# Graph attention network on one core: the first eight iterations of the schedule written out in another order

## The diff under test

Iterations 0 to 7 are written out on every engine, where 0 to 2 were, and the loops begin at `u = 8`. No instruction is added or taken away, apart from waits: it is the order of each engine's stream that changes. On TensorE `shift_through_w1(0)` goes ahead of `scores(2)` and of the first `aggregate`, where it was behind it, and `aggregate(1, 0)` goes ahead of the first `hidden`. On SyncE the third unit's input goes behind the first weight load, and `load_w1(1)` and `load_w1(2)` come earlier. On ScalarE `split_w1_high(1)` and on VectorE `row_max(3)`, `make_mask(4)` and the dot products of units 4 and on come later. At the loop's old start the dot products were five units ahead of `hidden` after iteration 2; now they come there over eight iterations. Some explicit waits of GpSimd are dropped.

```diff
@@ SyncE
             load_adj(1)
-            load_x(2)
             load_columns()
             load_w1(0)
+            load_adj(2)
+            load_x(2)
+            transpose_p_high(0)
             store_mask(0)
-            transpose_p_high(0)
-            load_adj(2)
+            store_mask(1)
             transpose_p_low(0)
+            load_w1(1)
+            load_w1(2)
+            transpose_p_high(1)
             load_x(3)
...
-            for u in range(3, U + 1):
+            for u in range(8, U + 1):
                 step(u)
@@ TensorE
             scores(0)
             columns()
             scores(1)
+            shift_through_w1(0)
             scores(2)
+            pe.wait_ge(s_b1, 1)
             aggregate(0, 0)
             aggregate(0, 1)
             pe.wait_ge(s_y, T * 1)
-            shift_through_w1(0)
-            pe.wait_ge(s_y, T * 1)
             shift_through_w1(1)
-            scores(3)
             pe.wait_ge(s_b1, 1)
             pe.wait_ge(s_y, T * 1)
             shift_through_w1(2)
+            scores(3)
+            pe.wait_ge(s_b1, 3)
+            aggregate(1, 0)
             pe.wait_ge(s_whi, 1)
             pe.wait_ge(s_w1lo, KD)
             hidden(0, 0)
-            pe.wait_ge(s_b1, 3)
-            aggregate(1, 0)
+            aggregate(1, 1)
             hidden(0, 1)
-            aggregate(1, 1)
             hidden(0, 2)
-            scores(4)
-            hidden(0, 3)
             pe.wait_ge(s_whi, 2)
             pe.wait_ge(s_w2lo, 1)
             project(0, 0)
+            hidden(0, 3)
+            project(0, 1)
             hidden(0, 4)
...
-            for u in range(3, U):
+            for u in range(8, U):
@@ ScalarE
-            x_high(0)
             leaky(0)
             exps(0)
             p_high(0)
+            x_high(0)
+            split_w1_high(0)
             leaky(1)
             exps(1)
             p_high(1)
             x_high(1)
-            split_w1_high(0)
             normalise1(0)
             n_high(0)
             split_w2_high(0)
             leaky(2)
             exps(2)
             p_high(2)
-            split_w1_high(1)
-            leaky(3)
             act.wait_ge(s_b1, 1)
             gelu(0, 0)
...
@@ VectorE
             negative_max(0)
+            node_dots(1, 1)
+            columns()
             make_mask(1)
-            node_dots(1, 1)
             node_dots(1, 0)
             p_low(0)
+            row_max(1)
+            node_dots(2, 1)
+            add_bias(0)
+            row_bias(1)
             denominator(0)
-            node_dots(2, 1)
-            row_bias(1)
-            row_max(1)
-            columns()
+            negative_max(1)
+            node_dots(2, 0)
             make_mask(2)
-            node_dots(2, 0)
-            negative_max(1)
-            row_bias(2)
-            node_dots(3, 1)
+            split_w1_low(0, 0)
+            denominator(1)
             residual(0, 0)
             residual(0, 1)
             layer_norm1_stats(0)
+            row_max(2)
+            p_low(1)
+            split_w1_low(0, 1)
+            row_bias(2)
+            node_dots(3, 1)
+            negative_max(2)
+            add_bias(1)
             node_dots(3, 0)
...
@@ GpSimd
-            pool.wait_ge(s_dots, 20)
             x_low(0)
             x_low(1)
-            pool.wait_ge(s_y, 4)
             rstd(0, 0)
-            pool.wait_ge(s_bias, 3)
             split_w2_low(0)
...
```

More of the change, by code:

```diff
@@ L348, in _ @@
+            transpose_n_high(0)
             load_adj(3)
[L349 to L353, removed]
+            transpose_n_low(0)
+            load_rows()
+            load_x(4)
+            transpose_p_high(2)
+            load_adj(4)
+            load_w2(1)
+            transpose_p_low(2)
+            load_adj(5)
+            transpose_n_high(1)
             store_mask(2)
-            transpose_p_low(1)
+            load_x(5)
@@ new lines, in _ @@
+            transpose_n_high(5)
+            load_x(11)
+            load_adj(9)
+            transpose_n_low(5)
+            transpose_p_high(7)
+            transpose_p_low(7)
+            load_adj(10)
+            transpose_n_high(6)
+            transpose_p_high(8)
+            load_adj(11)
+            transpose_n_low(6)
+            transpose_p_low(8)
+            transpose_n_high(7)
+            load_x(12)
+            load_x(13)
+            transpose_n_low(7)
+            load_adj(12)
@@ L391, in step @@
+            store_mask(9)
+            store_mask(10)
+            transpose_p_high(9)
+            transpose_p_low(9)
+            store_mask(11)
+            transpose_n_high(8)
+            transpose_n_low(8)
+            transpose_p_high(10)
+            store_mask(12)
+            load_adj(13)
+            transpose_p_low(10)
             def step(u):
@@ L513, in _ @@
             project(0, 0)
+            hidden(0, 3)
+            project(0, 1)
             hidden(0, 4)
-            project(0, 1)
+            project(0, 2)
             hidden(0, 5)
-            project(0, 2)
-            aggregate(2, 0)
[L519 to L523, removed]
+            project(0, 3)
+            hidden(0, 6)
+            scores(4)
+            hidden(0, 7)
+            project(0, 4)
+            aggregate(2, 0)
             project(0, 5)
             hidden(1, 0)
+            aggregate(2, 1)
+            hidden(1, 1)
             project(0, 6)
-            hidden(1, 1)
+            hidden(1, 2)
             project(0, 7)
-            hidden(1, 2)
+            hidden(1, 3)
             scores(5)
-            hidden(1, 3)
             project(1, 0)
@@ L534, in _ @@
             hidden(1, 4)
-            aggregate(3, 1)
             project(1, 1)
@@ L538, in _ @@
             project(1, 2)
+            aggregate(3, 1)
             hidden(1, 6)
@@ L547, in _ @@
             hidden(2, 2)
+            project(1, 7)
+            hidden(2, 3)
             scores(6)
-            project(1, 7)
+            project(2, 0)
             aggregate(4, 0)
-            hidden(2, 3)
-            project(2, 0)
             hidden(2, 4)
+            aggregate(4, 1)
             project(2, 1)
@@ L561, in _ @@
             project(2, 4)
+            hidden(3, 0)
+            project(2, 5)
+            hidden(3, 1)
+            project(2, 6)
+            hidden(3, 2)
+            project(2, 7)
+            aggregate(5, 0)
+            hidden(3, 3)
+            aggregate(5, 1)
+            hidden(3, 4)
+            project(3, 0)
+            hidden(3, 5)
+            project(3, 1)
+            hidden(3, 6)
+            project(3, 2)
+            scores(7)
+            project(3, 3)
+            hidden(3, 7)
@@ new lines, in _ @@
+            project(3, 4)
+            hidden(4, 0)
+            project(3, 5)
+            hidden(4, 1)
+            project(3, 6)
+            hidden(4, 2)
+            project(3, 7)
+            scores(8)
+            hidden(4, 3)
+            project(4, 0)
+            aggregate(6, 0)
+            hidden(4, 4)
+            project(4, 1)
+            hidden(4, 5)
+            aggregate(6, 1)
+            project(4, 2)
+            hidden(4, 6)
+            project(4, 3)
+            hidden(4, 7)
@@ new lines, in _ @@
+            project(4, 4)
+            hidden(5, 0)
+            project(4, 5)
+            scores(9)
+            hidden(5, 1)
+            project(4, 6)
+            hidden(5, 2)
+            project(4, 7)
+            hidden(5, 3)
+            aggregate(7, 0)
+            project(5, 0)
+            hidden(5, 4)
+            project(5, 1)
+            aggregate(7, 1)
+            hidden(5, 5)
+            project(5, 2)
+            hidden(5, 6)
+            project(5, 3)
+            hidden(5, 7)
@@ new lines, in _ @@
+            project(5, 4)
+            hidden(6, 0)
+            project(5, 5)
+            hidden(6, 1)
+            project(5, 6)
+            hidden(6, 2)
+            project(5, 7)
+            hidden(6, 3)
+            scores(10)
+            project(6, 0)
+            hidden(6, 4)
+            project(6, 1)
+            aggregate(8, 0)
+            project(6, 2)
+            hidden(6, 5)
+            aggregate(8, 1)
+            hidden(6, 6)
+            project(6, 3)
+            hidden(6, 7)
@@ new lines, in _ @@
+            project(6, 4)
+            hidden(7, 0)
+            project(6, 5)
+            hidden(7, 1)
+            project(6, 6)
+            scores(11)
+            project(6, 7)
+            hidden(7, 2)
+            hidden(7, 3)
+            project(7, 0)
+            hidden(7, 4)
+            aggregate(9, 0)
+            project(7, 1)
+            hidden(7, 5)
+            aggregate(9, 1)
+            project(7, 2)
+            hidden(7, 6)
+            project(7, 3)
+            hidden(7, 7)
@@ L563, in iteration @@
+            project(7, 4)
             def iteration(u, agg_, front):
@@ L762, in _ @@
             g_high(2, 4)
-            split_w1_high(2)
[L764 to L771, removed]
+            x_high(5)
```

(341 more changed lines are left out.)

169 lines of the change are left out of this document (69 added, 100 removed).

## The computation

```python
mask = adjacency_matrix.astype(jnp.float32) + jnp.eye(n, dtype=jnp.float32) > 0
x = node_features
for l in range(attn_w.shape[0]):
    si = x @ attn_w[l, :d]
    sj = x @ attn_w[l, d:]
    scores = si[:, :, None] + sj[:, None, :] + attn_b[l]
    scores = jnp.where(scores >= 0, scores, 0.2 * scores)
    scores = jnp.where(mask, scores, -jnp.inf)
    attn = jax.nn.softmax(scores, axis=-1)
    agg = jnp.einsum('bij,bjd->bid', attn, x)
    h = layernorm(x + agg, g1[l], beta1[l])
    ff = jax.nn.gelu(h @ W1[l] + b1[l], approximate=False) @ W2[l] + b2[l]
    x = layernorm(h + ff, g2[l], beta2[l])
...
x = _layernorm(x + _L0_gnn_ref(x, adj, ...), axis=-1)
```

## The kernel as it stood

| | |
|---|---|
| time, median of 3 | 1218.19 us (1217.36 to 1218.4) |
| the profiled execution's own time | 1218.05 us, span 1216.3 us |
| TensorE busy | 1174.3 us, 97% of the span |
| ScalarE busy | 1020.2 us, 84% |
| VectorE busy | 998.8 us, 82% |
| GpSimd busy | 858.8 us, 71% |
| chain that ended last | TensorE 93% of the span |
| weight load (1,024 KB), issue to landing | median 8.3 us, 6 loads |
| mean granted TensorE clock | 0.987 of full speed |

### Profiler output for the unedited kernel

One profiled execution on the slowest core, in us unless ns is written; L12 is line 12 of the kernel. 1 busy time (PEld: TensorE's weight loads), 2 busy tenths in 40 slices (PEclk: granted clock), 3 DMA queues, 4 the chain that ended last, 5 costly groups with the idle time before them and its releaser, 6 DMA issues.

```text
span 1216.3 us, 25146 instructions
## 1 busy us (share of the span) xinstructions
PE 1174.3 (97%) x8353; PEld 830.1 (68%) x8353; DVE 998.8 (82%) x3326; ACT 1020.2 (84%) x1846; POOL 858.8 (71%) x882
## 2 busy tenths in 40 slices
PE   2999999999999999999999999999999999999994
PEld 1867676767777676767677776767676777767663
DVE  6789888988888787788878887877888888887655
ACT  3799888888888888888888888888999999999663
POOL 1466776676676667666665766676788989997876
PEclk9699999999999999999999999999999999999998
DMA  7874643444232223433222223332343455444421
GB/s 243 236 184 96 159 94 79 105 122 88 53 62 53 54 59 63 55 53 61 53 53 53 62 53 53 59 62 57 81 102 88 104 106 96 87 107 99 108 60 64
DMA packets 248750, 107.17 MB, mean 88 GB/s; under 512 B 204936, under 2 KB 240812, under 8 KB 248620
## 3 DMA queue, kind: packets, MB, share of 16 engines
q1 hardware_dynamic: 248620, 105.57, 39.4%
HBM read 42.62 MB, written 12.58 MB: 45 GB/s over the span
## 4 chain that ended last, share of the span: by engine, by line
PE 93%; DMA 2%; DVE 2%; ACT 1%; POOL 1%; issue 1%; SPq 1%; ACTq 0%; DVEq 0%; POOLq 0%
PE f_bank L467 40%; PE f_bank L455 40%; PE xb L442 10%; PE s_bank L428 2%; PE xb L482 1%; DMA pt_lo<-p_lo 1%; DMA stage<-in_adj 1%; POOL x_store L1217 0%; ACT e L621 0%; DVE bs L919 0%; SPq L287 0%; DVE mask L849 0%; DVE ty L868 0%; POOL stage L1217 0%; POOL rs L1206 0%
## 5 line engine op out<-in xcount | busy, mean ns | idle before, releaser
L467 PE MATMUL f_bank<-w_hi,g_hi 128*128 128x256 bf16 x1532 | 417.6, 273 | 1.4 <-DVE g_lo L940 0.9
L467 PE MATMUL f_bank<-w_hi,g_lo 128*128 128x256 bf16 x1532 | 417.6, 273 | 0.0
L467 PE MATMUL f_bank<-w_lo,g_hi 128*128 128x256 bf16 x1532 | 417.6, 273 | 0.0
L940 DVE TENSOR_TENSOR g_lo<-f_bank,g_hi 128x512 bf16<-128x512 f32 x384 | 261.6, 682 | 84.5 <-ACT g_hi L663 83.8
L655 ACT ACTIVATE f_bank<-f_bank,cols 128x512 f32<-128x512 f32 x384 | 252.5, 658 | 92.6 <-PE f_bank L455 91.8
L455 PE MATMUL f_bank<-nt_hi,w_hi 128*128 128x512 f16 x768 | 291.6, 380 | 0.3 <-issue 0.3
L455 PE MATMUL f_bank<-nt_lo,w_hi 128*128 128x512 f16 x768 | 291.6, 380 | 0.0
L455 PE MATMUL f_bank<-nt_hi,w_lo 128*128 128x512 f16 x768 | 291.6, 380 | 0.0
L663 ACT ACTIVATE g_hi<-f_bank 128x512 bf16<-128x512 f32 x384 | 227.2, 592 | 55.4 <-PE f_bank L467 52.6
L1217 POOL TENSOR_TENSOR x_store<-x_store,g_row 128x512 f32<-128x512 f32 x94 | 157.7, 1698 | 128.0 <-DVE x_store L951 128.0
L467 PEld LDWEIGHTS f_bank<-w_hi,g_hi 128*128 128x128 bf16 x1532 | 149.8, 98 | 57.2 <-issue 2.9
(11 more groups left out here) (85 smaller groups left out, 1989.7 us busy)
## 6 DMA issues: line engine op xcount, KB each, us to landing
x_store<-in_x SPq DMA_DIRECT2D x16, 512.0 KB, 4.4
stage<-in_adj SPq DMA_DIRECT2D x16, 512.0 KB, 5.3
mask<-mask_store SPq DMA_DIRECT2D x32, 256.0 KB, 2.9
stage<-in_x SPq DMA_DIRECT2D x16, 512.0 KB, 3.9
out<-stage SPq DMA_DIRECT2D x15, 512.0 KB, 3.2
x_store<-in_L_gnn_W SPq DMA_DIRECT2D x6, 1024.0 KB, 8.3
mask_store<-mask SPq DMA_DIRECT2D x16, 256.0 KB, 2.8
pt_hi<-p_hi SPq DMA_TRANSPOSE x48, 3.1
```

The costliest lines, as they stand in the source:

```text
L467: mm = pe.matmul(f2_bank[:, t, :], a[q % 3][:, t * P:(t + 1) * P], b[:, l, c, :], start=(c == 0 and i == 0 and t % 2 == 0), stop=(c == FC ...
L940: dve.tensor_tensor(g_lo[q % 3][:], f1_bank[q % NB1][:], g_hi[q % 3][:], ALU.subtract)\
```

## Expected

The prediction took TensorE to bound the kernel, with only its idle time in the first 165 us to gain. Its terms, 5.5 - 0.5 + 1.2 = 6.2 us, gave 1212.0 us, range 1207.0 to 1217.5 us.

## On the chip

New time over old: 0.9959, so close to no change.

The changed kernel takes 1214.57 us (median of 13; 1213.51 to 1216.22) against 1218.88 us for the kernel before, measured beside it. The ratio is 0.9959, with a 95% interval of 0.9950 to 0.9968: 4 to 5 us faster. The profiled execution took 1215.14 us.

What follows compares the result with a forecast made beforehand.

Steps and rivals of the forecast that it cites:

- TensorE bounds the kernel: Whole kernel: TensorE is busy 1033.73 of 1036.00 us from 165 to 1201 us, so only earlier work can move the end.
- The early shift: Head: 32 first-layer shift matmuls through W1 run in TensorE's idle time before the first aggregate, bringing what follows 5.5 us sooner.
- late layer norm data: Head, before hidden: 0.5 us taken off because VectorE's low half, already late, is moved forward little.
- Half of the later idle time: From 125 to 165 us: 1.2 us of TensorE's 2.4 us idle time saved, as VectorE has less to do early.
- The strongest rival: Five more iterations, VectorE 90% busy: new order makes a 1 to 2 us wait in each; 1222 us; chance of slower 0.11.
- The sum: Whole kernel: 5.5 - 0.5 + 1.2 = 6.2 us gained, giving 1212.0 us.
- the later term: From 125 to 165 us: 1.2 us of TensorE's idle time counted as saved through leads that grow by single steps.
- The direction: Whole kernel: faster, chance 0.77, against 0.12 for no change and 0.11 for slower.

## Afterwards

### Why the time fell by 4 us, and where the prediction was right and wrong

The main cause, outright: the kernel became faster because 32 one-column matmuls, the shift of the first layer through W1, were moved from behind the first aggregate into a stretch where TensorE was idle. With these alone put back behind the aggregate, the kernel took 1220.14 us, 0.9998 of the kernel before, against 0.9959 for the change: 4.8 us, the whole gain. The other moves brought TensorE ahead in the head as well, by 3.76 us with these matmuls put back, but that was lost again behind it: without the early shift the sum of unit 8 came 1.42 us later than before. It became faster by 4 us rather than by 7 or more because GpSimd and VectorE got in each other's way in the written-out iterations. With five waits put back that hold GpSimd's low halves until VectorE's dot products are done, the kernel took 1207.78 us, 0.9904; some 1.4 us of that difference stood in its trace ahead of the first of the waits.

- **TensorE bounds the kernel, and only its first 165 us can move the end.** Right for the gain, which was made in the head; from unit 8 on the two traces lie 3.09 us apart and stay so. Wrong for the loss: the longest new wait, 2.41 us, ended at 175.98 us with half clock behind it, in a stretch (165 to 1201 us) in which the kernel before idled for 2.27 us in all.
- **The early shift is worth 5.5 us, of which 0.5 is lost to late layer norm data: 5.0 us.** Right in mechanism and near in size. The 32 matmuls ran from 16.02 to 22.85 us, ahead of the aggregate at 24.62 us, as forecast, though they took 6.83 us there and not 5.5. Put back alone they cost 4.8 us in time; in the traces TensorE came to the end of the third hidden product 3.90 us later with them put back (54.96 against 51.06 us). TensorE did not wait for late layer norm data: the aggregate of unit 1, moved ahead, filled the time.
- **Nothing else of the order was priced in the head.** That is a step which the prediction missed, both ways. By the third hidden product the lead was 7.66 us, not 5.0: 3.76 us of it were there with the shift put back. In part it was the clock: the first dense products ran at 2.4 GHz from about 46.3 us (a matmul of 512 columns took 0.38 us there), where before they still took 0.63 us at 50.25 us, which is about 1.12 us. With one trace each, and the same head at that mark between 49.01 and 51.98 us in five other traces, the split is rough. On the other side, the lead pays only if VectorE then reaches its first `g_lo`, the low half of the hidden product, in time. With the eight dot products of unit 4 put back ahead of it, TensorE waited 7.8 us for it, in part because the input of unit 4 landed only at 52.70 us, and the kernel took 1222.47 us, 1.0013 of the kernel before. With the new head on the old iterations 0 to 2 it took 1219.14 us, 0.9994: the lead was there, and was spent on waits of 1.6 us for dot products and 3.9 us for `g_lo`. Moving those dot products later there didn't help (1220.72 us), since the next wait, for GpSimd behind late rows, took their place; which of the remaining moves let the lead through was not separated.
- **Half of the later idle time, 1.2 us, is saved.** Wrong in sign. Between 125 and 165 us, the stretch meant, idle time did fall, from 2.43 to 0.55 us. But from the third hidden product to 401 us TensorE idled 2.01 us more than before, and lost 1.68 us more at half clock. The prediction reckoned with less work for VectorE and didn't ask what GpSimd, freed of its waits, would run against.
- **The strongest rival: new waits of 1 to 2 us in each of five iterations.** The kind was right, the size not: one wait of 2.41 us and several of 0.2 to 1.2 us. In all 4.57 us were given back, not enough to turn the gain.
- **The sum, 1212.0 us; measured 1214.57.** That it lies close is in part luck: the head gave 2.7 us more than forecast, and the later term had the wrong sign, 4.57 us lost where 1.2 us were to be saved. The direction rested on the early shift, which the runs bear out.

How the two engines get in each other's way can be read from the trace. Four VectorE instructions of 0.40 us, each with one tensor input and two scalars per row, took 4.88 us together while GpSimd ran half-tiles of 1.15 to 1.31 us back to back: each of the four ended 0.15 us after a GpSimd half-tile did, so each waited for one. VectorE dot products with two inputs from SBUF took 1.37 us instead of 0.42 beside GpSimd's low halves, as here in the changed kernel:

```profile
196.80 1.37 DVE L1079 SCALAR_TENSOR_TENSOR junk<-x_store,attn_row 128x256 f32<-128x256 f32 x1
```

```profile
196.50 2.68 POOL L1574 TENSOR_TENSOR x_lo<-x_store,x_hi 128x512 bf16<-128x512 f32 x2 [0.36 <-ACT x_hi L767]
```

With the three GpSimd pieces cut to an eighth of their columns and VectorE untouched, the four took 1.38 us and the kernel 1210.48 us, 0.9921. The Trainium skill, SBUF — State Buffer, section Who interferes with whom, says that a `tensor_scalar`, as the four are, can enter a mode in which it takes a pair of ports that VectorE shares with GpSimd, that in this mode whoever issues first has the pair for the whole instruction while "the other **fully blocks**", and that a VectorE instruction with two SBUF inputs contends with a GpSimd instruction that reads SBUF. The trace agrees with the waiting: one instruction in turn, 4.88 us for 1.37. Whether the four were in that mode no run here shows.

In the kernel before, the loop ran iterations 3 to 7, and there each of GpSimd's low halves waits until VectorE's dot products two units further on are done; the change dropped these waits, and others ahead of them, where it wrote the iterations out. One of VectorE's 384 dot products took more than 0.6 us before, nine after. VectorE's busy time rose by 14.1 us at an unchanged count; with the five waits back it fell by 5.8 us of that, and the rest stayed.

### What to carry to other kernels

A block of small work on the bounding engine is worth moving into that engine's idle head, but it pays only if the engines behind it reach their first result in time: read the slack at the first product (here 0.35 us) before counting the gain. A wait that looks needless on an engine off the critical path can be pacing: before dropping it, look at which instructions of the other engine it keeps apart, and watch for a rise of busy time at the same instruction count.

### What the runs showed of the hardware

- A wait of 2.41 us on TensorE at 173.6 us was followed by 3.4 us at 1.2 GHz in the changed kernel; a wait of 2.43 us at 139.0 us in the kernel before was followed by matmuls at full rate (0.27 us for 256 columns). Waits of nearly the same length thus differed by 1.68 us in what they cost.
- The profile grants a clock of 1.00 in the first 30 us after the change, but the first aggregate's matmuls of 256 columns take 0.42 us there, against 0.27 us later. In the head the durations are the better witness.
- The interference also hits instructions on four columns: a row bias took 1.22 us instead of 0.22.
